# Which product opens an accumulation bank, and which one covers its border: a bottleneck block followed by 64 small convolutions on one core

## The chip, the cores and the metric

The kernel runs on one core of a Trainium2 chip. The metric is the device time of one execution in microseconds (us); of several runs the median counts. Everything is float32 outside the matmuls. TensorE takes its operands rounded to a shorter float format, so each float32 product is made of three: high weights times high values, low weights times high values, high weights times low values, all summed in one accumulation bank.

## The reference

```python
# layer 0: a bottleneck block on x (64, 1024, 14, 14)
out = relu(bn(conv1x1(x, w1)))            # 1024 -> 256
out = relu(bn(conv3x3(out, w2)))          # 256 -> 256
out = bn(conv1x1(out, w3))                # 256 -> 1024
x = relu(x + softplus(residual_scale) * out)

# layer 1: 64 small models; each sees 16 channels of the list
# [x, x shifted by (-1,-1), (-1,0), ... (1,1)] (9 * 1024 channels, zeros outside the image)
per_g = perception.reshape(b, 64, 9 * 16, h, w)
hdn = relu(einsum('bmchw,mdc->bmdhw', per_g, w1) + b1)     # 144 -> 128, per model
dx = einsum('bmdhw,mcd->bmchw', hdn, w2) + b2              # 128 -> 16, per model
return x + dx
```

A model's 144 input channels are consecutive in the list of the shifted copies, so nearly all of them have one and the same shift.

## The kernel before

Three stages make layer 0 and leave its last sums in memory. The last stage, `layer1`, begins at about 922 us of the profile and is the one that the diff touches. It walks over 4 passes of 16 models; in each pass over 28 steps (4 batches of 16 images times 7 pairs of image rows). A step therefore works on a pair of rows of 16 images: 2 rows of 224 columns (14 pixels times 16 images), 448 columns in all. `place(step)` gives the pass `p` and the upper row `r` of the pair: 0, 2, ... 12. This text calls steps with `r` = 0 top steps, with `r` = 12 bottom steps, the other five of seven inner steps; there are 80 inner, 16 top and 16 bottom ones.

The 16 models of a step are two octets, `o` = 0 and 1. `hid(o, j)` is the accumulation bank of model `j` of octet `o`; there are 8 banks, and octet 1 uses those of octet 0 again, each after it was evicted. The 144 inputs of a model lie on 128 partitions, wrapped, so that it needs a *main* product set (`main_products`, 128 rows of weights) and a *rest* set (`rest_products`, 32 rows, four models at once in the four row groups of TensorE). Both are three products each (high, low, high; index `n`).

The shift of a model (`SHIFTS[shift_of(...)]`, a row shift and a column shift) is made by reading the values at another place. `inside(ring, tile, r, shift, whole)`, called by `shifted_product` (line 1095, where all these products are recorded), says which columns are touched. With `whole` it is always both rows and all 224 columns, the zeros kept around the image among them. Without, it is only what the image reaches: with a column shift 16 columns fewer per row (416 in place of 448), and where the row shift leaves the image (upwards in a top step, downwards in a bottom step) one row alone (224, or 208 with a column shift as well). The product that opens a bank has `start=True`.

The order on TensorE in a step is: `first_rests` (octet 0: these open its banks, whole; it stands at the end of the step before), `first_mains` (8 models, `j` in the order 0, 2, 4, 6, 1, 3, 5, 7), `second_mains` (octet 1, in the order 1, 3, 5, 7, 0, 2, 4, 6, each after a wait for the eviction of the bank; these open its banks), `second_rests` (octet 1's rests: even models, then odd ones), `second_phase` (line 1462: 64 recorded products of 128 weights rows and 32 weight columns over 224 columns; it begins when ScalarE has evicted the first half of model 0 of octet 1). The evictions write `h`: ScalarE takes the even positions (line 1257), VectorE the odd ones (line 1336). Octet 1's evictions start when all four row groups have ended a set of rests. In the fourth pass four of octet 1's models wrap around the channels; their mains are split in `half_products` (64 rows, two models at once).

VectorE's order in a step is written out: evictions of positions 1, 3, 5, 7 with low parts of values (line 1298) and a sum of values (1291) between them, two residual sums (1306), two more sums of values (1291), in 18 steps a part of the next pass's weights (lines 152 and 155), evictions of positions 9, 11, 13, 15 (1336, called evictions 9 to 15 here), four combinations into the result (1319), of which the third waits for the end of the second phase. The last half of the second phase's octet-1 products waits for eviction 15. `first_rests` of the next step waits for the fourth combination before its odd models.

Of the kernel before, what the change touches and what calls it, by code (L numbers as in the profile page):

```python
# [47 lines left out]
OCT = 8  # L48
# [23 lines left out]
def shift_of(k, beyond):  # L72

    return (9 * group_of(k) * GC) // C_IN + int(beyond)
# [941 lines left out]
def inside(ring, tile, r, shift, whole):  # L1016

    dr, dc = shift
    if whole:
        return two_rows(ring, tile, r + dr, NB + NB * dc), slice(0, 2), slice(0, ROW)  # L1020
    first, last = max(r + dr, 0), min(r + 1 + dr, H - 1)
    width, to = ROW - NB * abs(dc), NB * max(-dc, 0)
    a, b = row_at(tile, first), row_at(tile, last)
    at = ring[:, a, NB + NB * max(dc, 0):]
    rows = [[(b - a) * ROWP, 2]] if last > first else []
    return bass.AP(at.tensor, at.offset, [at.ap[0], *rows, [1, width]]), slice(first - r - dr, last - r - dr + 1), \
        slice(to, to + width)
# [9 lines left out]
def layer1(nc, x_t, xr_t, y3, y3_t, out_t, sources, mv, tmp, coef, pv, early):  # L1037
# [3 lines left out]
    with ExitStack() as c:  # L1041
# [30 lines left out]
        def place(step):  # L1072

            p, n = divmod(step, CHUNKS)
            return p, n % HPS * 2, n * COLS
# [4 lines left out]
        def hid(o, j):  # L1080

            return banks[(j % 2 == o) * 4 + j // 2][:, 0:COLS]
# [5 lines left out]
        def place_in(a, rows, cols):  # L1088

            at = as_rows(a)  # L1090
            return at[:, rows.start, cols] if rows.stop - rows.start == 1 else at[:, rows, cols]

        def shifted_product(to, w, side, tile, r, shift, whole, **flags):
            source, rows, cols = inside(side, tile, r, shift, whole)
            return nc.tensor.matmul(place_in(to, rows, cols), w, source, **flags)  # L1095
# [273 lines left out]
        def _(pe):  # L1369
            upper, lower = slice(0, P // 2), slice(P // 2, P)  # L1370

            def rest_products(step, o, odd):

                p, r, _ = place(step)
                for n, (w, side) in enumerate(((w_hi, v_hi), (w_lo, v_hi), (w_hi, v_lo))):
                    for q in range(4):
                        j, tile = 2 * q + odd, o + (q + 1) % 2
                        shift = SHIFTS[shift_of(p * WPP + o * OCT + j, 2 * p + tile == KT)]
                        rows = slice(q * QUARTER, (q + 1) * QUARTER)
                        first = o == 0 and n == 0  # L1380
                        ins = shifted_product(hid(o, j), w[p % 2][rows, WPP + 2 * o + odd, :], side[rows], tile, r,
                                              shift, first, start=first, stop=o == 1 and n == 2)
                        if o == 1 and n == 2:
                            ins.then_inc(first_done, 1)

            def main_products(step, o, j):
                p, r, _ = place(step)
                tile = o if j in (0, 1) else o + 1 if j in (6, 7) else WT + o
                shift = SHIFTS[shift_of(p * WPP + o * OCT + j, tile == 2 and p == PASSES - 1)]
                for n, (w, side) in enumerate(((w_hi, v_hi), (w_lo, v_hi), (w_hi, v_lo))):  # L1390
                    first = o == 1 and n == 0
                    ins = shifted_product(hid(o, j), w[p % 2][:, o * OCT + j, :], side, tile, r, shift, first,
                                          start=first, stop=o == 0 and n == 2)
                if o == 0:
                    ins.then_inc(first_done, 1)

            def half_products(step, js, halves, first):

                p, r, _ = place(step)
                for n, (w, side) in enumerate(((w_hi, v_hi), (w_lo, v_hi), (w_hi, v_lo))):  # L1400
                    for j, half in zip(js, halves):
                        tile = 2 if half == upper else 1
                        shift = SHIFTS[shift_of(p * WPP + OCT + j, tile == 2)]
                        ins = shifted_product(hid(1, j), w[p % 2][half, OCT + j, :], side[half], tile, r, shift,
                                              first and n == 0, start=first and n == 0, stop=False)
                        if n == 2:
                            ins.then_inc(half_done, 1)

            def first_mains(step):
                for j in ORDER:  # L1410
                    if j == 2:
                        pe.wait_ge(mix_done, 4 * min(step + 2, STEPS))
                    main_products(step, 0, j)

            def second_mains(step):

                wraps = 2 * (step // CHUNKS) + 1 == KT - 1
                for j in (1, 7, 0, 6) if wraps else ORDER[4:] + ORDER[:4]:
                    wait_evicted(step, j)
                    main_products(step, 1, j)  # L1420
                if wraps:
                    done = 8 * (step % CHUNKS)
                    for js in PAIRS_WRAPPED:
                        for j in js:
                            wait_evicted(step, j)
                        half_products(step, js, (lower, upper), True)
                    for n, js in enumerate(PAIRS_WRAPPED):
                        pe.wait_ge(half_done, done + 2 * n + 2)
                        half_products(step, js, (upper, lower), False)
# [9 lines left out]
            def first_rests(step):  # L1439
                p = step // CHUNKS  # L1440
                if step % CHUNKS == 0:
                    pe.wait_ge(w_step, 6 * (p + 1))
                pe.wait_ge(lo_done, 3 * min(step + 2, STEPS))
                if step >= 1:
                    pe.wait_ge(h_act, ACT_EVICTS * step)
                    pe.wait_ge(h_dve, OCT * step)
                rest_products(step, 0, 0)
                if step >= 1:
                    pe.wait_ge(comb_done, 4 * step)
                rest_products(step, 0, 1)  # L1450

            def second_rests(step):
                for odd in range(2):
                    if 2 * (step // CHUNKS) + 1 == KT - 1:
                        pe.wait_ge(half_done, 8 * (step % CHUNKS) + 6 + 2 * odd)
                    rest_products(step, 1, odd)
# [101 lines left out]
```

## Time and profile before

| | us |
|---|---|
| median of 3 runs | 2677.6 (2676.16 to 2678.31) |
| the profiled execution | 2678.34 |
| its span | 2676.5 |
| TensorE busy | 2609.0 (97%) |
| TensorE's weight loads busy | 2222.9 (83%) |
| VectorE busy | 2018.8 (75%) |
| ScalarE busy | 1469.4 (55%) |
| GpSimd busy | 680.9 (25%) |
| products of line 1095, high weights | 7392, 373 ns each as recorded |
| products of line 1095, low weights | 3696, 347 ns each as recorded |

The matmuls overlap each other in the records: one is recorded with 0.35 us, but the next begins 0.19 us after it. So what one costs is read from start to start, never from its recorded duration. A line of the timeline stands for as many instructions as its last number (x1, x2) says. In a main set the product with low weights is the middle of the three and has a line of its own; from one such line to the next is therefore exactly one set's time: a middle, a last and the following model's first product.

### The profile page before, as it was taken

To read this page: it belongs to the slowest core of one execution; us is meant where nothing else is said; L and a number is where in the kernel's file an instruction comes from. 1 tells how busy PE (TensorE), PEld (TensorE's weight loads), DVE (VectorE), ACT (ScalarE), POOL (GpSimd) and SP (SyncE) were. 2 spreads that over 40 slices of the span, in tenths; PEclk is the share of its full clock that TensorE was granted. 3 is DMA by queue.
4 is the path that set the end of the run, shared out by engine and by line. 5 is a ranking of instruction groups with operands and counts; after the bars stand their busy time and mean duration, and the time that the engine had idled before them with its cause. 6 is when DMAs were issued, how large, how long until landed. Compare 5 with 4: busy or idle time off the path is not lost.

```text
span 2676.5 us, 56694 instructions
## 1 busy us (share of the span) xinstructions
PE 2609.0 (97%) x22528; PEld 2222.9 (83%) x22528; DVE 2018.8 (75%) x2976; ACT 1469.4 (55%) x2446; POOL 680.9 (25%) x583
## 2 busy tenths in 40 slices
PE   8999799997999799999999999999999999999999
PEld 8999799997999687888888788788788788778877
DVE  5555687686556688888788888888888878888886
ACT  4444332314666556666666665665656656566564
POOL 0000454640000232232232223223223223222321
PEclk9999899998999899999999999999999999999999
DMA  6554000002556665555555555556555555555552
GB/s 236 192 192 165 36 1 1 1 1 98 185 206 226 199 195 186 174 182 184 173 192 194 174 181 183 176 176 201 182 174 187 179 174 184 182 172 178 177 179 77
DMA packets 250485, 425.18 MB, mean 159 GB/s; under 512 B 17160, under 2 KB 247560, under 8 KB 250120
## 3 DMA queue, kind: packets, MB, share of 16 engines
q1 hardware_dynamic: 250248, 421.93, 47.3%
q8 instruction: 160, 2.62, 0.4%
q14 instruction: 77, 0.63, 0.1%
HBM read 319.09 MB, written 102.78 MB: 158 GB/s over the span
## 4 chain that ended last, share of the span: by engine, by line
PE 63%; DVE 2%; issue 1%; DMA 0%; ACT 0%; DVEq 0%; SPq 0%; ACTq 0%
PE d_bank L1095 50%; PE d_bank L1462 13%; DVE y L1336 1%; DVE y L1291 0%; DVE d_y_res L1306 0%; DMA y<-y_spill 0%; DVE d_v L1298 0%; ACT d_v L1240 0%; ACT y L1241 0%; ACT y L1257 0%; DVE tmp L180 0%; SPq L1134 0%; DVE d_w_hi L155 0%; DVE d_res L1319 0%; DVEq L1041 0%
## 5 line engine op out<-in xcount | busy, mean ns | idle before, releaser
L1095 PE MATMUL d_bank<-d_v,d_w_hi 128*128 128x448 f32 (+7 forms) x7392 | 1325.0, 373 | 19.9 <-DVE d_v L1298 16.3
L1095 PEld LDWEIGHTS d_bank<-d_v,d_w_hi 32*128 32x128 f32 (+2 forms) x7392 | 846.2, 186 | 189.3 <-issue 124.0
L1220 POOL CAST d_v<-d_v 64x896 fp32r<-64x896 f32 x448 | 503.0, 1123 | 1219.2 <-ACT y L1241 1189.1
L1095 PE MATMUL d_bank<-d_v,d_w_lo 32*128 32x416 f32 (+6 forms) x3696 | 802.7, 347 | 0.0
L1257 ACT ACTIVATE y<-d_bank,par 128x448 f32<-128x448 f32 (+1 forms) x1008 | 555.9, 589 | 428.6 <-PE d_bank L1095 422.2
L1336 DVE TENSOR_SCALAR y<-d_bank,par 128x448 f32<-128x448 f32 x896 | 579.5, 678 | 277.0 <-PE d_bank L1095 276.6
L1095 PEld LDWEIGHTS d_bank<-d_v,d_w_lo 32*128 32x128 f32 (+2 forms) x3696 | 433.8, 187 | 10.2
L1462 PE MATMUL d_bank<-y,d_w_out 128*32 128x224 f32 x7168 | 366.6, 355 | 4.2 <-DVE y L1336 1.0
L1462 PEld LDWEIGHTS d_bank<-y,d_w_out 128*32 128x32 f32 x7168 | 210.1, 109 | 154.9 <-ACT y L1257 69.7
L1291 DVE SCALAR_TENSOR_TENSOR y<-y,coef 128x448 f32<-128x448 f32 x336 | 291.0, 893 | 9.2 <-DMA y<-y_spill 9.1
L1246 ACT ACTIVATE d_x_res<-d_y_res,d_coef_sk 128x448 f32<-128x448 f32 x224 | 150.1, 671 | 249.9 <-DVE d_y_res L1306 249.9
L1298 DVE TENSOR_TENSOR d_v<-y,d_v 128x448 fp32r<-128x448 f32 x336 | 233.0, 694 | 0.2
L1240 ACT ACTIVATE d_v<-y,coef 128x448 fp32r<-128x448 f32 x336 | 222.4, 662 | 12.8 <-DVE y L1291 12.8
L1306 DVE SCALAR_TENSOR_TENSOR d_y_res<-d_y_res,d_coef_sk,d_x_res 128x448 f32<-128x448 f32 x224 | 225.7, 1046 | 0.0
L1241 ACT ACTIVATE y<-y,coef 128x448 f32<-128x448 f32 x336 | 221.6, 660 | 0.0
L450 PE MATMUL b_m<-b_v_hi,b_w_hi 128*128 128x448 f32 x528 | 192.5, 365 | 17.6 <-DVE b_v_lo L565 14.5
L1319 DVE SCALAR_TENSOR_TENSOR d_res<-d_bank,par,d_x_res 128x224 f32<-128x224 f32 x448 | 180.3, 444 | 37.8 <-PE d_bank L1462 37.8
L450 PE MATMUL b_m<-b_v_hi,b_w_lo 128*128 128x448 f32 x528 | 191.6, 363 | 0.0
L450 PE MATMUL b_m<-b_v_lo,b_w_hi 128*128 128x448 f32 x528 | 189.4, 359 | 0.0
L981 PE MATMUL c_ps<-c_z_hi,c_w_hi 128*128 128x448 f32 x448 | 164.6, 367 | 14.9 <-DVE c_z_lo L940 14.9
L956 DVE BATCH_NORM_STATS2 c_stats<-c_y 128x6 f32<-128x448 f32 x224 | 131.9, 618 | 56.8 <-ACT c_y L914 56.8
L316 PE MATMUL a_ps<-a_x_hi,a_w_hi 128*128 128x448 f32 x448 | 164.8, 368 | 8.0 <-DVE a_x_lo L282 7.2
(113 smaller groups left out, 2546.1 us busy)
## 6 DMA issues: line engine op xcount, KB each, us to landing
y<-x_dram SPq DMA_DIRECT2D x84, 672.0 KB, 5.2
y<-y_spill SPq DMA_DIRECT2D x84, 672.0 KB, 6.6
y_spill<-c_y SPq DMA_DIRECT2D x28, 1792.0 KB, 6.3
d_x_res<-xr_dram SPq DMA_DIRECT2D x112, 448.0 KB, 6.1
out_dram<-d_res SPq DMA_DIRECT2D x224, 224.0 KB, 2.1
a_x<-x_dram SPq DMA_DIRECT2D x26, 1792.0 KB, 7.0
d_y_res<-y_spill SPq DMA_DIRECT2D x112, 112.0 KB
y<-x_dram SPq DMA_DIRECT2D x28, 448.0 KB, 3.7
```

What stands on the lines that cost most here:

```text
L450: return nc.tensor.matmul(as_rows(to)[:, :, at:at + width], w, as_rows(v)[:, :, source:source + width], **flags)
L1095: return nc.tensor.matmul(place_in(to, rows, cols), w, source, **flags)
L1220: nc.gpsimd.tensor_copy(two_rows_of_tiles(ring[half], WT, 2, r), two_rows_of_tiles(ring[half], tile, 2, r)).then_inc(mix_done, 1)
L1240: nc.scalar.activation(two_rows(v_hi, t, r, NB), as_rows(y_win[:, u % 2, t, :]), ACT.Relu, bias=shift)
L1241: nc.scalar.activation(x_win[:, u % 2, t, :], y_win[:, u % 2, t, :], ACT.Relu, bias=shift)\
L1257: nc.scalar.activation(h[:, n % HB, cols], hid(pos // OCT, k % OCT)[:, cols], ACT.Relu, bias=pv("hid_b")[:, k:k + 1]).then_inc(h_act, 1)
L1291: nc.vector.scalar_tensor_tensor(y_win[:, s, t, :], y_win[:, s, t, :], coef[:, (2 * place(u)[0] + t) % KT, 0:1], x_win[:, s, t, :], op0=AL ...
L1298: nc.vector.tensor_tensor(two_rows(v_lo, t, r, NB), as_rows(x_win[:, u % 2, t, :]), two_rows(v_hi, t, r, NB).bitcast(F32), ALU.subtract).t ...
L1306: nc.vector.scalar_tensor_tensor(y_res[:, step % 2, o, :], y_res[:, step % 2, o, :], coef_sk[:, 2 * place(step)[0] + o, 0:1], x_res[:, ste ...
L1319: nc.vector.scalar_tensor_tensor(res[:, o, columns(half)], acc(o, half), pv("out_b")[:, c:c + 1], x_res[:, step % 2, o, columns(half)], op ...
L1336: nc.vector.tensor_scalar(h[:, n % HB, :], hid(pos // OCT, k % OCT), pv("hid_b")[:, k:k + 1], 0.0, ALU.add, ALU.max).then_inc(h_dve, 1)
L1462: ins = nc.tensor.matmul(acc(o, half)[col:col + OC], w_out[step // CHUNKS % 2][:, o * OCT + j, :], h[:, o * OCT + ORDER.index(j), columns( ...
```

## The change

The diff changes which products are whole. In octet 1 the mains (and the halves of the fourth pass) still open the banks, but only over the columns that the image reaches. The first of octet 1's three rests becomes whole, and with it the border columns, which no product touched until then, get their value. `skip_group_check` is a flag for the build alone. No instruction is added, removed or moved, and no wait.

```diff
@@ rest_products @@
                         ins = shifted_product(hid(o, j), w[p % 2][rows, WPP + 2 * o + odd, :], side[rows], tile, r,
-                                              shift, first, start=first, stop=o == 1 and n == 2)
+                                              shift, n == 0, start=first, stop=o == 1 and n == 2,
+                                              skip_group_check=o == 1)
@@ main_products @@
                     first = o == 1 and n == 0
-                    ins = shifted_product(hid(o, j), w[p % 2][:, o * OCT + j, :], side, tile, r, shift, first,
-                                          start=first, stop=o == 0 and n == 2)
+                    ins = shifted_product(hid(o, j), w[p % 2][:, o * OCT + j, :], side, tile, r, shift, False,
+                                          start=first, stop=o == 0 and n == 2, skip_group_check=o == 1)
@@ half_products @@
                         ins = shifted_product(hid(1, j), w[p % 2][half, OCT + j, :], side[half], tile, r, shift,
-                                              first and n == 0, start=first and n == 0, stop=False)
+                                              False, start=first and n == 0, stop=False, skip_group_check=True)
```

In `rest_products`, `first` is `o == 0 and n == 0`, before and after.

## Rows read from the trace of the kernel before

**Rows 1.** Busy us by engine in the second pass; then PEclk, DMA share, GB/s.
```profile
1358.00:1797.00 439.00, 437.89 (x4526) 356.38 (x4528) 365.01 (x572) 269.30 (x480) 129.11 (x115) 1.00 0.56 184
```

**Rows 2.** Waits: engine line, what ended them, us in total, times, longest.
```profile
DVE y L1336 <- PE d_bank L1095: 276.6, 202, 3.9
...
PEld d_bank L1462 <- DVE y L1336: 3.6, 6, 0.9
```

**Rows 3.** Timeline of TensorE, an inner step of the second pass (start, us, what).
```profile
1525.41 0.35 PE L1095 MATMUL d_bank<-d_v,d_w_lo 128*128 128x416 f32 x1
...
1527.69 0.35 PE L1095 MATMUL d_bank<-d_v,d_w_lo 128*128 128x416 f32 x1
...
1528.27 0.37 PE L1095 MATMUL d_bank<-d_v,d_w_lo 128*128 128x448 f32 x1
...
1528.88 0.37 PE L1095 MATMUL d_bank<-d_v,d_w_lo 128*128 128x448 f32 x1
...
1530.11 0.35 PE L1095 MATMUL d_bank<-d_v,d_w_lo 128*128 128x416 f32 x1
...
1532.44 0.35 PE L1095 MATMUL d_bank<-d_v,d_w_lo 128*128 128x416 f32 x1
```

**Rows 4.** Timeline of TensorE, a bottom step of the second pass.
```profile
1573.57 0.27 PE L1095 MATMUL d_bank<-d_v,d_w_lo 128*128 128x208 f32 x1
...
1573.91 0.27 PE L1095 MATMUL d_bank<-d_v,d_w_lo 128*128 128x208 f32 x1
...
1578.31 0.26 PE L1095 MATMUL d_bank<-d_v,d_w_lo 128*128 128x208 f32 x1
...
1578.74 0.26 PE L1095 MATMUL d_bank<-d_v,d_w_lo 128*128 128x208 f32 x1
```

**Rows 5.** Timeline of the weight loads, same step: the second phase begins.
```profile
1580.51 1.29 PEld L1462 LDWEIGHTS d_bank<-y,d_w_out 128*32 128x32 f32 x32 [0.40 <-ACT y L1257]
```

**Rows 6.** Timeline of VectorE; in brackets idle us before the line, and its end.
```profile
1008.63 0.81 DVE L1319 SCALAR_TENSOR_TENSOR d_res<-d_bank,par,d_x_res 128x224 f32<-128x224 f32 x2 [0.17 <-PE d_bank L1462]
...
1148.69 0.81 DVE L1319 SCALAR_TENSOR_TENSOR d_res<-d_bank,par,d_x_res 128x224 f32<-128x224 f32 x2 [0.34 <-PE d_bank L1462]
...
1163.62 0.81 DVE L1319 SCALAR_TENSOR_TENSOR d_res<-d_bank,par,d_x_res 128x224 f32<-128x224 f32 x2 [0.36 <-PE d_bank L1462]
...
1257.13 0.81 DVE L1319 SCALAR_TENSOR_TENSOR d_res<-d_bank,par,d_x_res 128x224 f32<-128x224 f32 x2 [0.25 <-PE d_bank L1462]
...
1474.49 0.81 DVE L1319 SCALAR_TENSOR_TENSOR d_res<-d_bank,par,d_x_res 128x224 f32<-128x224 f32 x2 [0.17 <-PE d_bank L1462]
...
1533.88 2.46 DVE L1336 TENSOR_SCALAR y<-d_bank,par 128x448 f32<-128x448 f32 x4 [0.23 <-PE d_bank L1095]
...
1578.33 1.95 DVE L1291 SCALAR_TENSOR_TENSOR y<-y,coef 128x448 f32<-128x448 f32 x2
1580.20 2.45 DVE L1336 TENSOR_SCALAR y<-d_bank,par 128x448 f32<-128x448 f32 x4
...
1583.55 0.81 DVE L1319 SCALAR_TENSOR_TENSOR d_res<-d_bank,par,d_x_res 128x224 f32<-128x224 f32 x2 [0.18 <-PE d_bank L1462]
...
1592.75 1.95 DVE L1291 SCALAR_TENSOR_TENSOR y<-y,coef 128x448 f32<-128x448 f32 x2
1594.73 2.46 DVE L1336 TENSOR_SCALAR y<-d_bank,par 128x448 f32<-128x448 f32 x4
...
1598.27 0.81 DVE L1319 SCALAR_TENSOR_TENSOR d_res<-d_bank,par,d_x_res 128x224 f32<-128x224 f32 x2 [0.37 <-PE d_bank L1462]
...
2017.95 0.81 DVE L1319 SCALAR_TENSOR_TENSOR d_res<-d_bank,par,d_x_res 128x224 f32<-128x224 f32 x2 [0.20 <-PE d_bank L1462]
...
2032.49 0.81 DVE L1319 SCALAR_TENSOR_TENSOR d_res<-d_bank,par,d_x_res 128x224 f32<-128x224 f32 x2 [0.35 <-PE d_bank L1462]
...
2340.59 2.46 DVE L1336 TENSOR_SCALAR y<-d_bank,par 128x448 f32<-128x448 f32 x4 [0.54 <-PE d_bank L1095]
...
2355.49 2.46 DVE L1336 TENSOR_SCALAR y<-d_bank,par 128x448 f32<-128x448 f32 x4 [0.18 <-PE d_bank L1095]
```

## The prediction

> **What bounds the kernel now.** I read the busy times of the last stage first. In the second pass TensorE is busy for 437.89 of 439.00 us at a granted clock of 1.00, its 2.4 GHz level, and VectorE for 365.01, 83% [rows 1]. The waits come next: VectorE waits 202 times for TensorE's hidden products, 276.6 us in all, while only six second phases wait for a VectorE eviction [rows 2]. So TensorE sets the pace, and what it saves counts wherever VectorE can follow. The third thing to read is where it can't, and for that the mean is of no use: it takes VectorE's timeline step by step.
>
> **Prices on TensorE, start to start.** A main set of three 416-column products takes (1527.69 - 1525.41) / 4 = 0.570 us, and this is octet 0, whose sets have that form already; three of 448 take 0.61 [rows 3]. That is 0.0133 us for 32 columns, which is 32 / 2.4 GHz. Octet 1's set of 448, 416, 416 takes (1532.44 - 1530.11) / 4 = 0.58 [rows 3], between the two as it should be. In a bottom step three of 208 take 0.34 us in octet 0, but 448, 208, 208 take 0.43 in octet 1 [rows 4]: a main that falls from 448 to 208 columns saves 0.09; I take 0.093, (0.61 - 0.34) / 3 = 0.090 being one bound and 0.10 (the 240 columns at 2.4 GHz) the other. I use the same for 224 columns.
>
> The Trainium skill ("TensorE: Matmul & The Clock Gate", section "LDWEIGHTS (loading the stationary operand)") has a weight load cost its column count over 1.2 GHz, 107 ns for 128 columns, whatever its rows. By that a product of 208 columns can't follow the one before it after its own 87 ns. The trace agrees: 0.34 / 3 = 0.113 us [rows 4]. Counted by columns alone, a fall to 208 would save 0.117, and the sum below would be about 0.8 us larger.
>
> The narrow output of two separate runs of 208 is a form that octet 0 writes at the low price, so the form itself costs nothing [rows 3]. The Trainium skill speaks against it ("PSUM — Partial Sum Buffer", section "Specifications (TRN2)"): any non-contiguous access pattern slows matmuls significantly. Here the measurement decides; 416 columns in two runs are cheaper than 448 in one, by just their columns.
>
> **What is removed.** From `shift_of`, octet 1's mains have, pass by pass, 6, 5, 5 column shifts among 8, and in the fourth pass 2 among 4, beside two pairs of halves which both have one. Of the row shifts 2, 3, 3, 2 point up and 3, 3, 2, 2 point down. In an inner step a pass thus saves 6, 5, 5, 4 units of 0.0133 us.
> In top and bottom steps the row shifts that leave the image save 0.093 each and the other column shifts a unit: top 2 and 4, 3 and 3, 3 and 3, 2 and 3; bottom 3 and 4, 3 and 3, 2 and 4, 2 and 3.
>
> **What is added.** Rests run in four row groups; I take each to run at its own pace, and the eviction waits for the slowest. Among the even models of octet 1 at least one row group has 416 columns in each of its three products in every step; it becomes 448, 416, 416: one unit, 0.013 us, in all 112 steps, 1.5 us. In top and bottom steps the group that was at 208 grows by 240 columns but still ends ahead of the others: nothing. The odd models' rests grow too, but the second phase does not wait for them: it begins after a weight-load idle of 0.40 us that ends with ScalarE's eviction of an even model [rows 5], and 0.013 fits below that. Without that cover they would cost up to another 1.5 us. Bounds for the whole item: 0 and 4.5 us (the widest if the group at 208 were paid in 32 steps, 32 x 0.093 = 3.0, on top of 1.5).
>
> So a step's path on TensorE shortens by: inner 5, 4, 4, 3 units, 0.066, 0.053, 0.053, 0.040 us; top 0.225, 0.305, 0.305, 0.212; bottom 0.318, 0.305, 0.225, 0.212 (for example 3 x 0.093 + 4 x 0.013 - 0.013 = 0.318). Over 20 inner, 4 top and 4 bottom steps a pass that is 4.2 + 4.2 + 4.2 = 12.6 us. No other engine's work changes.
>
> **What VectorE lets through.** Its chain in a step begins with eviction 1, in octet 0, which the change does not touch, and ends with eviction 15, on which the last quarter of the second phase waits. If TensorE arrives earlier by more than that chain's slack, the rest of the gain turns into a wait there. The slack can be read. First the idle time before eviction 9: 0.23 in an inner step, 0.18 and 0.54 in a top and bottom step of the fourth pass. Then the idle time before the third combination, less what is left of it when VectorE is late, 0.17, as in a bottom step with a part of the weights in it (1474.49) [rows 6]. Where nothing is idle, instructions overlap by 0.08: 1578.33 + 1.95 = 1580.28 against 1580.20 [rows 6], so a gap has 0.08 on top.
>
> - Inner steps, 80: slack well over 0.07, except in three of the 12 with weight parts (one shows 0.17 at 1008.63 [rows 6], nothing left): 4.2 - 0.2 = 4.0 us.
> - Fourth pass, 8: at least 0.18 + 0.08 = 0.26, so all of 0.212: 1.7 us.
> - First three passes, top steps without weight parts, three each. Pass 1: 0.36 - 0.17 = 0.19 and the overlap [rows 6]: I count the full 0.225, 0.68 us. Pass 2: 1594.73 - (1592.75 + 1.95) = 0.03, with 0.08 and 0.37 - 0.17 = 0.20 together 0.31, just enough for 0.305: 0.92 us. Pass 3: 0.35 - 0.17 = 0.18 of 0.305 [rows 6]: 0.54 us.
> - Bottom steps without weight parts, three each. Pass 1: 0.34 and 0.25 less 0.17 [rows 6], the former twice: 0.17 + 0.08 + 0.17 = 0.42 us of 0.95. Pass 2: 0.18 - 0.17 = 0.01 [rows 6]: 0.03 us of 0.92. Pass 3: 0.20 - 0.17 = 0.03 [rows 6]: 0.09 us of 0.68.
> - The one top and one bottom step with weight parts in each of those passes, six: the six second phases that wait for VectorE already [rows 2]: nothing.
>
> Sum: 4.0 + 1.7 + 0.68 + 0.92 + 0.54 + 0.42 + 0.03 + 0.09 = 8.4 us, of the 12.6 that TensorE saves. The profiled execution took 2678.3 (span 2676.5 and 1.8 around it); it would come to 2669.9. Against the median, 0.7 lower, the forecast is 2677.6 - 8.4 = 2669.2 us. A measurement of this kernel tells 0.2%, 5.4 us, from no change: below 2672.2 is faster.
>
> **The rivals.**
> - *VectorE is no cap.* Its late chain moves forward with the step, say because its operations run shorter once they are displaced against those of the other engines. Then all 12.6 us arrive: 2665.0. Against it: in a late step the chain runs without any idle time from its first eviction on. 0.09.
> - *VectorE caps earlier.* The top steps of the first three passes, where my slack is only just enough, give nothing, nor do their bottom steps: 4.0 + 1.7 = 5.7 us, 2671.9. For it: 0.31 against 0.305 is no margin. 0.12.
> - *The wide rests are paid for fully.* If the row groups march together, a group that grows from 208 to 448 holds all four: 3.0 us in 32 steps and some 0.5 for odd models, 8.4 - 3.5 = 4.9: 2672.7. Nothing in the rows shown decides it; it needs groups that wait for each other though they write different banks. 0.07.
> - *The other side: a narrow product that opens a bank costs extra.* Before, every opener is whole, so no row shows this one. Opening as such is free: whole openers run at the same 0.61 per set as whole products in octet 0. But if preparing the bank for columns that the opener does not write takes time, it is paid at about 532 narrow mains and 56 pairs of halves, 588 times. From 8.4 / 588 = 0.014 us on it eats the gain; at 0.03 us the time is 2677.6 - 8.4 + 17.6 = 2686.8. 0.04.
>
> The diff's meaning can fail too, if a later product over columns that no one opened added to old contents. The Trainium skill ("PSUM — Partial Sum Buffer", section "The four PSUM rules") says that an opening product clears the written marks of the whole bank and a later one overwrites where the mark is clear. No trace shows this, and it changes no time.
>
> **How the numbers follow.** 0.68 for the forecast, the rivals as given. The likeliest's own range is 2667.5 to 2671.2 (the price of a half-height product between 0.087 and 0.10, the slacks by 0.03 each). The range for 8 in 10 takes in both neighbours: 2664.5 to 2673.0. Faster: the forecast, the first two rivals less a part of the second that lies on the border, 0.86. Same: that part and the third, 0.10. Slower: 0.04.
>
> **What the changed profile would show.** Octet 1's sets at 0.57 instead of 0.58 to 0.59 in inner steps, and 0.34 instead of 0.43 in bottom steps; if they stay, the price is wrong or the fourth rival holds. The first rests of octet 1 at 448 columns everywhere, with ScalarE's eviction a unit later after their start. The waits of the second phase for VectorE's line 1336 up from 6 to about 25 times, and the idle time before the third combination at 0.17 in the bottom steps of the first three passes; if these stay at 6, VectorE was no cap. Inner steps shorter by 0.04 to 0.07 us. What would make the forecast wrong: a VectorE chain that changes its length, since its slack decides over a third of the saving.

## The result and the profile after

The changed kernel's median is 2673.6 us (22 runs, 2668.4 to 2681.9), against 2681.4 us (22 runs, 2676.2 to 2688.2) of the kernel before on the same chips. The ratio is 0.9972, 95% interval 0.9963 to 0.9981: faster by 0.28%, some 7.5 us (5 to 10). The forecast was 8.4 us less, and it was made from a base of 2677.6; the base alone had moved by 3.8 us, and 2673.6 lies outside the range of 2664.5 to 2673.0. The profiled execution took 2669.17 us, its span 2667.3 (before: 2676.5).

The page of the changed kernel, busy times and VectorE's evictions:

```profile
PE 2593.5 (97%) x22528; PEld 2212.6 (83%) x22528; DVE 2017.6 (76%) x2976; ACT 1469.5 (55%) x2446; POOL 681.6 (26%) x583
...
L1336 DVE TENSOR_SCALAR y<-d_bank,par 128x448 f32<-128x448 f32 x896 | 579.2, 677 | 271.4 <-PE d_bank L1095 271.1
```

TensorE is busy 15.5 us less, but the span is only 9.2 shorter. Of the 15.5, 11.0 lie in the last stage (1743.4 against 1732.4); the other 4.5 stand ahead of it, in code that did not change. VectorE waits 271.1 us for the hidden products where it waited 276.6 [rows 2].

TensorE's waits for VectorE's evictions, two of them in the second phase (its product line is 1465 now; columns as in rows 2):

```profile
PEld d_bank L1465 <- DVE y L1336: 6.6, 10, 1.2
...
PE d_bank L1465 <- DVE y L1336: 3.1, 7, 0.7
...
PEld d_bank L1095 <- DVE y L1336: 2.9, 9, 0.5
```

The first of them was 3.6 us in 6 times [rows 2]; the other two were, before:

```profile
PEld d_bank L1095 <- DVE y L1336: 1.5, 4, 0.4
...
PE d_bank L1462 <- DVE y L1336: 1.0, 3, 0.4
```

The timeline of TensorE in the same inner step as [rows 3], octet 1's mains, and then in the bottom step of [rows 4], the two that touch one row:

```profile
1526.27 0.35 PE L1095 MATMUL d_bank<-d_v,d_w_lo 128*128 128x416 f32 x1
...
1528.55 0.35 PE L1095 MATMUL d_bank<-d_v,d_w_lo 128*128 128x416 f32 x1
...
1574.08 0.27 PE L1095 MATMUL d_bank<-d_v,d_w_lo 128*128 128x208 f32 x1
...
1574.42 0.27 PE L1095 MATMUL d_bank<-d_v,d_w_lo 128*128 128x208 f32 x1
```

Four sets take 2.28 us, 0.570 each, where they took 0.5825, and the half-height set takes 0.34 where it took 0.43. In these rows octet 1 now runs at octet 0's prices, and a narrow opener costs nothing beyond its columns.

The same bottom step on VectorE, on ScalarE, and the beginning and the last quarter of its second phase on the weight loads:

```profile
1576.20 2.45 DVE L1336 TENSOR_SCALAR y<-d_bank,par 128x448 f32<-128x448 f32 x4
...
1579.53 0.81 DVE L1319 SCALAR_TENSOR_TENSOR d_res<-d_bank,par,d_x_res 128x224 f32<-128x224 f32 x2 [0.17 <-PE d_bank L1465]
...
1575.71 2.50 ACT L1257 ACTIVATE y<-d_bank,par 128x224 f32<-128x224 f32 x5 [0.60 <-PE d_bank L1095]
...
1576.21 0.54 PEld L1465 LDWEIGHTS d_bank<-y,d_w_out 128*32 128x32 f32 x16 [0.40 <-ACT y L1257]
...
1578.76 0.56 PEld L1465 LDWEIGHTS d_bank<-y,d_w_out 128*32 128x32 f32 x16 [0.48 <-ACT y L1257]
```

VectorE's evictions 9 to 15 end at 1578.65, and the last quarter of the second phase begins 0.11 us behind them. That wait is put down to ScalarE in the row, but ScalarE's five evictions had ended at 1578.21; the engine that ended last is VectorE. This is the cap. This step took 14.53 us before and takes 14.52 now, though octet 1's mains in it take 0.3 us less.

From the recorded starts of the matmuls every step can be cut in pieces. Of each step: the first rests and octet 0's mains; octet 1's mains (halves among them); octet 1's rests up to the second phase; the second phase up to the next step's first rest. Sums in us over steps 1 to 111. Step 0 is left out, because it waits for the first loads and took 22.3 to 27.0 us whatever the kernel, and step 111, which has no step behind it, goes up to its last product:

```
                              octet 0   octet 1  octet 1  second   together
                              and rests mains    rests    phase
before                         677.9    529.3    163.0    357.5    1727.6
before, run again              677.7    529.3    163.0    357.5    1727.5
changed                        677.5    515.9    164.4    361.5    1719.3
changed, run again             677.8    515.9    164.4    361.5    1719.6
before, rests wide             677.7    529.3    164.8    357.4    1729.1
changed, rests narrow          677.4    515.9    163.2    361.8    1718.4
before, early sum              677.7    528.8    163.0    357.2    1726.7
changed, early sum             677.5    515.4    164.4    360.6    1717.8
changed, weights moved         677.7    515.9    164.4    356.8    1714.8
before, late copies            677.8    528.4    163.0    353.2    1722.5
changed, late copies           677.6    514.7    164.4    353.2    1710.0
changed, eviction 7 early      677.7    515.0    164.4    361.5    1718.6
changed, late copies and
  eviction 7 early             678.0    514.5    164.4    353.1    1710.0
```

Between two executions of the same kernel a piece repeats to 0.3 us and the sum as well, so single profiles tell effects of half a microsecond in this stage, which whole runs cannot. The change: mains 13.4 less, rests 1.4 more, second phase 4.0 more, together 8.1 less. Twenty of the 110 second phases with a step behind them take over 3.25 us now, against six before.

### The profile page after: what moved, and what is told of

The parts are those of the page before. It is cut to its first block, busy times and chain, and to the rows that moved or that the text cites. A ratio compares the mean times of both kernels' runs of the same rounds, so it can differ in the third digit from the quotient of the medians.

```text
span 2667.3 us, 56694 instructions
## 1 busy us (share of the span) xinstructions
PE 2593.5 (97%) x22528; PEld 2212.6 (83%) x22528; DVE 2017.6 (76%) x2976; ACT 1469.5 (55%) x2446; POOL 681.6 (26%) x583
## 4 chain that ended last, share of the span: by engine, by line
PE 62%; DVE 2%; issue 1%; DMA 1%; SPq 0%; ACT 0%; DVEq 0%; ACTq 0%
PE d_bank L1095 49%; PE d_bank L1465 13%; DVE y L1336 1%; DVE y L1291 0%; DMA coef_spill<-coef 0%; DVE d_y_res L1306 0%; DMA y<-y_spill 0%; SPq L1183 0%; DVE d_v L1298 0%; SPq L1153 0%; ACT y L1257 0%; SPq L1165 0%; DVE d_w_lo L152 0%; SPq L1134 0%; DVE d_res L1319 0%
## 5 line engine op out<-in xcount | busy, mean ns | idle before, releaser
L1095 PE MATMUL d_bank<-d_v,d_w_hi 32*128 32x448 f32 (+8 forms) x7392 | 1311.6, 372 | 19.5 <-DVE d_v L1298 16.2
L1336 DVE TENSOR_SCALAR y<-d_bank,par 128x448 f32<-128x448 f32 x896 | 579.2, 677 | 271.4 <-PE d_bank L1095 271.1
```

Source lines behind the costliest of these rows:

```text
L1336: nc.vector.tensor_scalar(h[:, n % HB, :], hid(pos // OCT, k % OCT), pv("hid_b")[:, k:k + 1], 0.0, ALU.add, ALU.max).then_inc(h_dve, 1)
```

## The experiments

Every ratio is to the kernel before.

**1. The rests alone.** The kernel before, with this one edit:

```diff
-                                              shift, first, start=first, stop=o == 1 and n == 2)
+                                              shift, n == 0, start=first, stop=o == 1 and n == 2)
```

> The kernel before, with octet 1's first rests whole and its mains still opening the banks whole: the added cost alone. Row groups at their own pace (my theory): the stretch from octet 1's first rest to the second phase grows by 0.013 to 0.018 us in nearly every step, 1.5 to 2 us over 112 steps, no more in top and bottom steps than in inner ones. Rival, the four groups march together: on top of it about 0.09 us in each of the 32 top and bottom steps, 4.5 to 5 us in all.

Measured: ratio 1.0021 (1.0006 to 1.0036). The stretch of the rests grows by 1.8 us and nothing else moves; top and bottom steps grow by 0.016 each on the mean, as the inner ones do. So the rival's price, 0.09 for each group that grows from 208 to 448, is not paid. But this does not yet tell groups at their own pace from groups that march together product by product: by the shifts, every set of even rests of octet 1 has a group with 416 columns and none with more, so either way a set grows by 32 columns. The starts tell it. In the kernel before, in the bottom step of [rows 4], the even rests have 416, 416, 208 and 208 columns and the odd ones 448, 448, 224 and 416:

```profile
1579.36 0.52 PE L1095 MATMUL d_bank<-d_v,d_w_hi 32*128 32x208 f32 x6
1579.59 0.43 PE L1095 MATMUL d_bank<-d_v,d_w_lo 32*128 32x224 f32 x2
```

The six are, by their starts, the third products of the two groups with 208 columns (1579.36), the first products of the odd set in the same two groups (1579.47), and only then the third products of the groups with 416 (1579.52). The groups do run at their own pace.

**2. The mains alone.** The changed kernel with the first rests narrow again:

```diff
-                                              shift, n == 0, start=first, stop=o == 1 and n == 2,
+                                              shift, first, start=first, stop=o == 1 and n == 2,
```

> The changed kernel with octet 1's first rests narrow again, so that the border columns of octet 1's banks get no value (this part of the computation is left out): the saving alone. My theory: octet 1's mains take what they take in the changed kernel (516.3 us over the stage against 531.9 before), the stretch of rests is back at the old length (about 2 us less than after the change), and since top and bottom steps are held by VectorE only the inner steps show it: the last stage is 1.2 to 1.5 us shorter than after the change, 9.5 shorter than before. Rival, a narrow opener costs something that the whole rests hide: mains or rests come out otherwise than the sum of the two parts (this run's and the rests' alone).

Measured: ratio 0.9977 (0.9963 to 0.9990), of which whole runs can say no more. Mains 515.9, the same as after the change; rests 163.2, as before; 0.9 us less than the changed kernel rather than 1.2 to 1.5. The two parts add up: 13.4 less on the mains, 1.2 to 1.8 more on the rests. No cost of a narrow opener is hidden, to within half a microsecond over the stage.

**3 and 4. Slack for VectorE by an earlier sum.** In both kernels one sum of values goes into VectorE's idle time:

```diff
                 if ahead:
                     lo(step + 2, 0)
+                if further:
+                    window_sum(step + 3, 0)
                 evict(step, 1)
...
                 evict(step, 3)
-                if further:
-                    window_sum(step + 3, 0)
                 evict(step, 5)
```

> The kernel before with one sum of values (line 1291, 0.6 us) moved on VectorE from between evictions 3 and 5 to ahead of eviction 1, where VectorE stands idle for 1.5 to 1.9 us. VectorE's chain gets 0.6 us of slack. Theory (VectorE is the bound only in the six top and bottom steps with weight parts, where the second phase waits 0.42, 0.85, 0.58, 0.80, 0.56 and 0.95 us longer than elsewhere): these lose up to 0.6 each, some 3.4 us in all, nothing elsewhere: ratio 0.9987. Rival, the sum's data are not in memory so early: VectorE waits for the load ahead of eviction 1 and the step grows; not faster, or slower.

> The changed kernel with the same move. If VectorE's chain is what held back the saving (5 us as waits in the second phase, and the wait for eviction 7 in the fourth pass's bottom steps), nearly all that octet 1's mains save arrives: the last stage 10.5 to 12 us shorter than in the kernel before with the early sum, 14 us shorter than in the kernel before, ratio 0.9948. Rival, the saving is lost to something else (ScalarE, the loads, the combination): the difference between the two kernels with the early sum stays at 8 us, ratio to the kernel before 0.9957.

Measured: ratios 1.0002 (0.9991 to 1.0013) and 0.9972 (0.9962 to 0.9982), that is the same as without the early sum in either. The steps of the stage gain 0.9 and 1.5 us in place of 3.4 and 5 to 6. This was a miss. The idle time was filled, but the chain behind it did not get shorter by 0.6 us. VectorE in the bottom step of [rows 4], before, and with the early sum:

```profile
1575.11 0.76 DVE L1298 TENSOR_TENSOR d_v<-y,d_v 128x448 fp32r<-128x448 f32 x1
...
1576.38 2.03 DVE L1306 SCALAR_TENSOR_TENSOR d_y_res<-d_y_res,d_coef_sk,d_x_res 128x448 f32<-128x448 f32 x2
```
```profile
1579.54 0.62 DVE L1298 TENSOR_TENSOR d_v<-y,d_v 128x448 fp32r<-128x448 f32 x1
...
1581.34 1.14 DVE L1298 TENSOR_TENSOR d_v<-y,d_v 128x448 fp32r<-128x448 f32 x1
```

The low part that follows eviction 5 is the one that takes 1.14 us instead of 0.76. It begins 0.51 us earlier in its step and ends only 0.13 earlier. Elsewhere in the same chain pairs of operations that can take 0.68 us each take 2.03 (the residual sums above) and 1.95 [rows 6]. Something holds VectorE's operations with two inputs from SBUF, the memory on the chip that all these values lie in, but not its evictions, which read an accumulation bank (0.67 to 0.69 everywhere). GpSimd's copies are at work at just that time; its row in the kernel before:

```profile
1574.33 4.88 POOL L1220 CAST d_v<-d_v 64x896 fp32r<-64x896 f32 x4 [10.75 <-ACT y L1241]
```

The Trainium skill has a rule for it ("SBUF — State Buffer", section "SBUF: two separate sides"): VectorE and GpSimd share a port pair as an exclusive lock, which a VectorE operation with two SBUF inputs needs too, and the loser waits for the whole instruction of the other. By it the lengthened operations are waits for a copy's end, and evictions from the banks should be spared. The trace agrees. Two copies and two lengthened operations of this step, before:

```profile
1576.80 1.14 POOL L1220 CAST d_v<-d_v 64x896 fp32r<-64x896 f32 x1
...
1578.00 1.21 POOL L1220 CAST d_v<-d_v 64x896 fp32r<-64x896 f32 x1
...
1577.06 1.35 DVE L1306 SCALAR_TENSOR_TENSOR d_y_res<-d_y_res,d_coef_sk,d_x_res 128x448 f32<-128x448 f32 x1
...
1578.33 1.35 DVE L1291 SCALAR_TENSOR_TENSOR y<-y,coef 128x448 f32<-128x448 f32 x1
```

The copies end at 1577.94 and 1579.21, the two operations at 1578.41 and 1579.68, each 0.47 us behind a copy. So it is in the whole stage: of VectorE's 896 operations of lines 1291, 1298 and 1306, 442 took over 0.72 us, and every one of the 442 ended 0.47 to 0.48 us behind the end of a copy. The low part with the early sum is one of these: its copy ended 0.13 us earlier in the step, and so did it. Experiments 6 and 7 move the copies.

**5. The weight parts moved.** Two of three pairs go to inner steps, and the loads with them:

```diff
-W_AT = (3, 4, 6, 7, 9, 10)
+W_AT = (3, 4, 8, 9, 11, 12)
+RAW_AT = (1, 4, 9)
...
-                    if n in (1, 4, 7):
-                        load_raw(p + 1, n // 3)
+                    if n in RAW_AT:
+                        load_raw(p + 1, RAW_AT.index(n))
```

> The changed kernel with the two weight parts of steps 6 and 7 of the first three passes (a bottom and a top step) moved to inner steps, so that the weight work stands in steps 3, 4, 8, 9, 11 and 12. Theory (VectorE's chain is the bound of those six steps, and the changed products' saving is lost there): they lose the waits in the second phase of about 0.6 to 1.1 us each, 4 to 5 us in all, and end as long as the other bottom and top steps of their pass; inner steps 4, 9 and 12, which now carry a 1.2 us part, may give back 0.1 us each. Last stage near 1738 us against 1742.5. Rival: the weight work is hidden and those steps are long for another reason (a load): stage unchanged.

Measured: ratio 0.9945 (0.9928 to 0.9962). 4.5 us less than the changed kernel, all in the second phase. The six steps lose 1.08, 0.58, 1.11, 0.58, 1.12 and 0.60 us, and step 9 of each pass gives back 0.1. These six were bound by VectorE.

**6 and 7. GpSimd's copies beside the evictions.** In both kernels one wait is added for GpSimd:

```diff
                 pool.wait_ge(hi_done, 3 * u + 3)
+                if u >= 2:
+                    pool.wait_ge(first_done, (u - 2) * WPP + 12)
                 mix(v_hi, u, 4 * u)
```

> The changed kernel with GpSimd's four copies of a step (line 1220, 1.1 us each) held back until octet 1's even hidden products are done, so that they run beside VectorE's evictions from the banks and no longer beside its two-input operations (lines 1298, 1306, 1291), which are recorded at 1.35 instead of 0.75 and 0.68 us where they now meet a copy. Theory (VectorE's slack is eaten by those meetings, and with them gone the whole saving arrives): VectorE's chain is 1.3 us shorter in every step, the waits of the second phase beyond 3.18 us vanish (9 us over the stage, those of the six steps with weight parts among them), last stage 1733 us, ratio to the kernel before 0.9935. Rival: the copies come too late for the next step's third main set, TensorE waits there, and the first mains' stretch grows by up to 1 us a step.

> The kernel before with the same late copies. Theory: it loses only the 4 us of waits that it has in its six steps with weight parts; last stage 1746.5 us, ratio 0.9985. The difference to the changed kernel with late copies is then the change's effect without VectorE as a cap: 13 to 14 us, against 8.5 with it. If that difference stays at 8.5, VectorE was not what held the rest back.

Measured: 0.9914 (0.9895 to 0.9933) for the changed kernel, 0.9983 (0.9970 to 0.9995) for the one before. The chain on VectorE in the bottom step of [rows 4], changed kernel with late copies, the copies themselves, and the stage's groups before and with late copies (the lines 1291, 1298 and 1306 are 1293, 1300 and 1308 there):

```profile
1579.34 1.27 DVE L1308 SCALAR_TENSOR_TENSOR d_y_res<-d_y_res,d_coef_sk,d_x_res 128x448 f32<-128x448 f32 x2
1580.53 1.27 DVE L1293 SCALAR_TENSOR_TENSOR y<-y,coef 128x448 f32<-128x448 f32 x2
1582.82 2.46 DVE L1338 TENSOR_SCALAR y<-d_bank,par 128x448 f32<-128x448 f32 x4 [1.02 <-PE d_bank L1095]
...
1582.91 3.99 POOL L1220 CAST d_v<-d_v 64x896 fp32r<-64x896 f32 x4 [10.24 <-PE d_bank L1095]
...
L1293 DVE SCALAR_TENSOR_TENSOR y<-y,coef 128x448 f32<-128x448 f32 x336 | 218.1, 678 | 10.5 <-DMA y<-y_spill 10.5
L1308 DVE SCALAR_TENSOR_TENSOR d_y_res<-d_y_res,d_coef_sk,d_x_res 128x448 f32<-128x448 f32 x224 | 142.4, 677 | 0.0
```
```profile
L1291 DVE SCALAR_TENSOR_TENSOR y<-y,coef 128x448 f32<-128x448 f32 x336 | 291.0, 893 | 9.2 <-DMA y<-y_spill 9.1
L1306 DVE SCALAR_TENSOR_TENSOR d_y_res<-d_y_res,d_coef_sk,d_x_res 128x448 f32<-128x448 f32 x224 | 225.7, 1046 | 0.0
```

Of the operations of the three lines 3 take over 0.72 us instead of 442. The two pairs take 1.27 us each instead of 2.03 and 1.95, the means of one operation fall from 1046 and 893 ns to 677 and 678, four copies take 3.99 instead of 4.88, and VectorE stands idle for 1.02 us ahead of eviction 9 in a step in which it had been late. Every second phase is at its own length (353.2 us over the stage in both kernels). Between these two kernels the change is worth 12.5 us (1722.5 against 1710.0): mains 13.7 less, rests 1.4 more, second phase nothing. That is the change's effect with no cap, but for the 0.2 us that experiment 9 still finds at eviction 7. The rival, that TensorE would wait for the late copies, falls: octet 0's mains keep their length. Late copies shorten the steps of both kernels, of the one before by 5.1 us and of the changed one by 9.3. The ratio 0.9914 says too much: by its steps the changed kernel with late copies is 17.6 us below the kernel before, 0.9934, and experiment 9, with the same 1710.0 us, came out at 0.9949. Between these two sets of runs the changed kernel with late copies (the second with eviction 7 early as well) moved by 5.3 us (2659.2 and 2664.5) and the kernel before by 3.0 the other way (2681.9 and 2678.9), which is the size of the steps between the groups of times (experiments 10 and 11); the intervals of so few runs do not cover it.

**8. Eviction 7 in the fourth pass.** The changed kernel, in the bottom steps of the fourth pass:

```diff
+                last_rows = p == PASSES - 1 and at % HPS == HPS - 1
+                if last_rows:
+                    evict(step, 7)
                 if ahead:
                     lo(step + 2, 2)
-                evict(step, 7)
+                if not last_rows:
+                    evict(step, 7)
```

> The changed kernel with eviction 7 ahead of the low part (line 1298) on VectorE in the fourth pass's four bottom steps. In these the fourth of octet 1's mains began at the same time before and after the change, 0.06 us behind the end of eviction 7. Theory: that eviction is what ate their saving; octet 1's mains there take 0.2 us less, 0.8 us over the stage, from 0.03 to 0.2 us saved per step. Rival: the main waits for something else that ends then by chance: nothing changes in these steps.

Measured: in the first three of these bottom steps octet 1's mains take 0.28 us less (0.83 in all), in the fourth, which has no low part left, nothing; ratio to the kernel before 0.9956 (0.9939 to 0.9973); by the steps it is 0.7 us less than the changed kernel, which whole runs cannot tell. So this eviction was what ate their saving. What the rows show, before and changed: the fourth main and eviction 7.

```profile
2445.82 0.27 PE L1095 MATMUL d_bank<-d_v,d_w_lo 128*128 128x224 f32 x1
2445.93 0.57 PE L1095 MATMUL d_bank<-d_v,d_w_hi 128*128 128x224 f32 x2
2446.34 0.36 PE L1095 MATMUL d_bank<-d_v,d_w_lo 128*128 128x448 f32 x1
...
2445.30 0.67 DVE L1336 TENSOR_SCALAR y<-d_bank,par 128x448 f32<-128x448 f32 x1
```
```profile
2437.48 0.28 PE L1095 MATMUL d_bank<-d_v,d_w_lo 128*128 128x224 f32 x1
2437.59 0.76 PE L1095 MATMUL d_bank<-d_v,d_w_hi 128*128 128x224 f32 x2
2438.18 0.37 PE L1095 MATMUL d_bank<-d_v,d_w_lo 128*128 128x448 f32 x1
...
2437.15 0.67 DVE L1336 TENSOR_SCALAR y<-d_bank,par 128x448 f32<-128x448 f32 x1
```

From the middle product of the third main to that of the fourth it was 0.52 us and is 0.70: before, the fourth main came at the moment when eviction 7 had just ended (2445.97), and in the changed kernel it comes early and stands for it (2437.82).

**9. Both together.** Late copies and eviction 7 early, in the changed kernel.

> The changed kernel with GpSimd's late copies and, in the fourth pass's bottom steps, eviction 7 ahead of the low part. If the two limits are separate (the meetings with GpSimd's copies, and eviction 7), both gains stand together: last stage 1732.8 less up to 0.1 us in each of three of the four bottom steps, that is 1732.5 us; ratio to the kernel before 0.9925, and level with the changed kernel with late copies alone. Rival: the two compete for the same slack and nothing is left for eviction 7: 1732.8.

Measured: ratio 0.9949 (0.9936 to 0.9963) where 0.9925 was expected, 0.07 us less in each of three steps, 0.2 in the mains, but 1710.0 together, level with the late copies alone. The two compete for most of the slack: with the copies late the low part is no longer lengthened and eviction 7 comes earlier by itself, so that of the 0.28 us a step 0.07 is left.

**10 and 11. The same kernels again.**

> The kernel before, unchanged, to see what differs between its own executions. The times of one kernel gather near three values some 5.3 us apart (2677, 2682, 2688 for this one). Theory: the steps lie in the first stage, which took 287 to 288 us in seven of the profiles so far and 292 to 293 in three, whatever the kernel; the last stage repeats to 0.5 us (1751.0). Rival: the last stage itself varies, and then stage sums of single profiles prove nothing about the change.

> The changed kernel, unchanged, for the same question: last stage 1742.5 within 0.5 us if single profiles can be trusted, first stage at 287 or at 292 us, and the profiled execution's time 5 us apart between the two.

Measured: 1727.5 and 1719.6 us in the steps of the stage, against 1727.6 and 1719.3: its steps repeat to 0.3. With step 0 the stage differs by 0.8 between the two executions of the kernel before. Ratios 1.0001 (0.9989 to 1.0014) and 0.9978 (0.9959 to 0.9997). Both profiled executions ran their first and their third stage in the shorter of two times (below), so the times of one and the same kernel have no profile on either side of a step of 5 us; what there is comes from other kernels. The first stage's and the third stage's products, which are the same in all of them, in the kernel before and in the changed kernel with late copies (duration as least/median/most, then the first and the last start):

```profile
L316 PE MATMUL a_ps<-a_x_hi,a_w_hi x448: 362/365/712, 7.2 to 282.3; 128*128 128x448 f32 x150
...
L981 PE MATMUL c_ps<-c_z_hi,c_w_hi x448: 362/365/739, 631.3 to 905.3; 128*128 128x448 f32 x150
```
```profile
L316 PE MATMUL a_ps<-a_x_hi,a_w_hi x448: 363/368/713, 8.4 to 288.1; 128*128 128x448 f32 x150
...
L981 PE MATMUL c_ps<-c_z_hi,c_w_hi x448: 368/368/741, 637.1 to 916.5; 128*128 128x448 f32 x150
```

Either stage runs at one of two paces: 275 or 280 us, and 274 or 279 us from the first to the last start, with medians of 365 or 368 ns. The granted clock was 1.00 in the first stage at either pace. Over all profiles the first stage was slow in three and the third in three, one of them both; these are five kernels that differ in the last stage alone. The one with both is the changed kernel with late copies, whose profiled execution took 2671.3 us with a last stage as short as any, while its other runs lie at 2656.6 to 2664.7.

## Why the prediction was right and wrong

- *The price of columns: right in sum, and by some luck.* 0.570 and 0.34 us per set, as read from octet 0. The saving on the mains was to be 12.6 + 1.5 = 14.1 us, 13.9 without step 0; without a cap it is 13.7. The inner steps gave 5.9 of it where 5.3 were summed, top and bottom steps 7.9 where it was 8.6: the unit was priced a tenth too low and the half-height main nearly a tenth too high.
- *The whole rests, one unit in every step, 1.5 us: right* (1.4; 1.8 alone). Own pace of the row groups, assumed there, is shown by the starts in experiment 1. The rival that made them march was priced wrongly: with a group of 416 columns beside the one of 208 in every set, marching too would have cost one unit and not 0.093.
- *The cap by VectorE in the second phase: right in place and size.* 4.2 us were to turn into waits; the second phase grew by 4.0. By groups of steps, forecast and measured: top steps of the first three passes, without step 0, 1.92 and 2.0 us, bottom steps 0.54 and 0.5. Inner steps 4.0 and 4.9: their mains gained 5.8 against 5.3 from the unit price, and the rests took 0.9. What I named as the sign, 6 waits of the second phase becoming about 25, came as 10 only in the table of waits, where most of the late ones stand under ScalarE; counted by their length, second phases over 3.25 us went from 6 to 20. The other sign, 0.17 ahead of the third combination, was there.
- *The fourth pass, "slack at least 0.26, so all of 0.212: 1.7 us": wrong.* It gave 0.9, and 1.3 with the copies late. The slack was taken at eviction 9 alone. Eviction 7 is a second place where TensorE meets VectorE, and with four mains in place of eight it comes as early as the fourth main. The table of waits had a row for line 1095 on VectorE's line 1336, 1.5 us in 4 times, that I did not follow; it was the one to read. That the sum still met the 8.1 us of the steps is luck as well: the inner steps gave 0.9 more than forecast, the fourth pass 0.8 less.
- *The base: wrong, and the step for which the time missed its range.* "2677.6 - 8.4": the three runs that I started from, and the profiled execution as well, lay in the lowest of the groups in which this kernel's times come, some 5 us apart. 22 runs have their median 3.8 us higher, 2681.4; less the same 8.4 that is 2673.0, and 2673.6 was measured. Had the forecast gone as a ratio, 0.9969, it would have been inside the interval. The range covered the bounds of the change's cost and nothing of the base's own spread.
- *Why VectorE was late at all* was not in the prediction. It took 1306's pair with 2.03 us and 1291's with 1.95 as they stood. Over a third of that, 1.4 us a step, was waiting beside GpSimd. To take it away is worth 9.3 us to the changed kernel, more than the change without it (8.1), and 5.1 to the kernel before; and with the copies late the change brings 12.5 us.

That the 5 us steps of the base lie in the first and the third stage is shown for kernels that differ only behind them, or in code of the last stage. What makes a stage take one pace or the other stays open; it was not tried.

## What to carry to other kernels

Where an accumulation bank is opened by the widest product out of habit, open it with a narrow one and let a product that runs beside those of other row groups cover the rest; here the mains paid for every column, and of the rests only the widest row group counted. Before counting a saving on the busiest engine, look step by step at the second busiest: add its idle time in the chain up to the next place where the two meet, at every such place and not only the last. And state a small effect as a ratio, since three runs do not tell where a kernel's median lies.

## What the runs showed of the hardware

VectorE's operations with two SBUF inputs took up to 1.35 us beside GpSimd's copies in the step shown, instead of 0.68, and all 442 lengthened ones of the stage ended 0.47 to 0.48 us behind the end of a copy. Four copies in a row took 4.88 instead of 3.99 us; the evictions from the banks took 0.67 to 0.69 us in either case. Products of 32 rows in the four row groups did not keep the order of the program: groups with 208 columns began the next set's products (1579.47) before groups with 416 had begun the last ones of theirs (1579.52). A product sequence of unchanged code ran at one of two paces, with 365 or 368 ns per recorded product, which over 1344 products made 5 us, at a granted clock of 1.00 in the first stage either way.
